# Graph network in four layers: two of eight groups of edges summed by a product of counts in the second layer

### What does this kernel compute?

```python
h = jnp.maximum(_layernorm(x, axis=-1), 0.0)
# _L1_gnn_ref(h, edge_index, W, b)
deg = jax.ops.segment_sum(ones, dst, num_segments=N)
dinv = jnp.where(deg > 0, jax.lax.rsqrt(deg), 0.0)
norm = dinv[src] * dinv[dst]
h = x @ W
msg = h[src] * norm[:, None]
agg = jax.ops.segment_sum(msg, dst, num_segments=N)
return jax.nn.relu(agg + b)            # the caller adds x
```

### Which lines change?

Of the groups 24 to 111, which now run in a loop of eight, the third and the fourth of each eight (together one pair, in slot 1 of `COUNT`) are no longer gathered. Their sum is the product of the pair's counts (49 tiles of nodes, float16) with three bf16 parts of `table1`, which are made once, during the first 21 groups, and held in SBUF: in the memory of `X` and in half of `HT`. `X` is stored in memory before the loop and loaded again behind it. ScalarE copies the product, and three transposes sum its parts into the windows of both groups. The gathers use three slots instead of four. `TURN` keeps one slot, and the pairs of slot 1, now two of four instead of one of four, are transposed only in the dense stage.

```diff
+EIGHTS = GROUPS // 8
+FIRST_DENSE = 3
+BY_PRODUCT = (2, 3)
+GATHERED = GROUPS - len(BY_PRODUCT) * (EIGHTS - FIRST_DENSE)
+SLOTS = 3
-LATE_TURNED = (3,)
+LATE_TURNED = (1, 3)
...
+        def over_eights(eng, body):
+            for c in range(8 * FIRST_DENSE):
+                body(AtEight(c // 8, c % 8, c))
+            with eng.Fori(FIRST_DENSE, EIGHTS) as v:
+                for r8 in range(8):
+                    body(AtEight(v, r8, None))
+            for c in range(8 * EIGHTS, GROUPS):
+                body(AtEight(c // 8, c % 8, c))
...
 # SyncE
+            def x_out(k, b, had):
+                sp.wait_ge(n1b["x"], k + 1)
+                sp.dma_start(node_rows(x_kept, k), chunk(X, k)).then_inc(x_in[0], 16)
+            over_chunks(sp, (0, counts1), (7, table1_out), (7, x_out))
...
+                if a.known == 8 * EIGHTS:
+                    sp.wait_ge(e1["agg"], 8 * EIGHTS - 4)
+                    for k in range(NCH):
+                        sp.dma_start(chunk(X, k), node_rows(x_kept, k)).then_inc(x_in[min(k + 1, NCH - 2)], 16)
...
 # GpSimd
             def gather1(a):
-                pool.wait_ge(e1["idx"], a.c + 1)
-                if a.had(4):
-                    pool.wait_ge(e1["agg"], a.c - 3)
+                if a.by_product:
+                    return
+                pool.wait_ge(e1["idx"], a.m + 1)
+                if a.had(SLOTS):
+                    pool.wait_ge(e1["agg"], a.c - a.to_slots_last + 1)
...
 # ScalarE, in copy_counts
+                if part_step(a, 0) is not None:
+                    high1(part_step(a, 0))
+                if part_step(a, 1) is not None:
+                    middle1(part_step(a, 1))
+                if a.known is None and a.r8 == 4:
+                    act.wait_ge(by_product["made"], a.eight - FIRST_DENSE + 1)
+                    fn(product_stage, PRODUCT, ACT.Copy).then_inc(by_product["copied"], 1)
...
 # VectorE, in edges1
+                if a.known is None and a.r8 == 5:
+                    add_window(e1, c - 3, True, SUM1[:, 0:W])
+                    add_window(e1, c - 2, True, SUM1[:, W:2 * W])
+                if a.had(1) and not (a.known is None and a.r8 in (3, 4)):
                     add_window(e1, c - 1, a.had(2), AGG1)
+                if a.had(1) and a.has(1) and not (a.known is None and a.r8 in (1, 2)):
+                    one_hot1(c + 1, other, 4 if a.known is None and a.r8 in (3, 4) else 2)
+                if part_step(a, 1) is not None:
+                    rest1(part_step(a, 1))
+                if part_step(a, 2) is not None:
+                    low1(part_step(a, 2))
...
 # TensorE
+            def product1(a):
+                pe.wait_ge(cb["copied"], len(PASSES) * a.c)
+                pe.wait_ge(p1["act"], 2 * NCH)
+                pe.wait_ge(p1["dve"], 2 * NCH)
+                pe.wait_ge(e1["added"], a.c - 2)
+                for t in range(NT):
+                    for first, end, moving in tile_parts1(t):
+                        last = mm(PRODUCT[:, first * F:end * F], COUNT[:, 1, t, :], moving, start=t == 0,
+                                  stop=t == NT - 1, skip_group_check=True)
+                last.then_inc(by_product["made"], 1)
+
+            def turn1_sum(a):
+                pe.wait_ge(by_product["copied"], a.eight - FIRST_DENSE + 1)
+                for i in range(3):
+                    last = mm(SUM1, product_stage[:, i * F:(i + 1) * F], ident[:, :], start=i == 0, stop=i == 2,
+                              is_transpose=True)
+                last.then_inc(e1["agg"], 2)
...
             def edges1(a):
                 build(a.c, a.b, a.had(1))
...
+                if a.r8 == 4:
+                    product1(a)
+                elif a.r8 == 5:
+                    turn1_sum(a)
+                if a.r8 not in (3, 4):
+                    aggregate1(AtEight(a.eight, a.r8 - 1, None) if a.r8 else AtEight(a.eight - 1, 7, None))
```

More of the change, by code:

```diff
@@ L51 @@
 PASS_BANKS = ((0, 1, 2), (3, 4), (0, 1))
+EIGHTS = GROUPS // 8
+FIRST_DENSE = 3
+BY_PRODUCT = (2, 3)
+BY_ROWS = [r for r in range(8) if r not in BY_PRODUCT]
+GATHERED = GROUPS - len(BY_PRODUCT) * (EIGHTS - FIRST_DENSE)
+SLOTS = 3
+IN_X = 32
 SPLIT = 4 * CH
-LATE_TURNED = (3,)
+LATE_TURNED = (1, 3)
 OUTSIDE = 12000.0
@@ L79, in has, with __init__, ahead_of_last @@
         return self.known is None or self.known + n < GROUPS
+class AtEight(At):
+    def __init__(self, v, r8, known):
+        c = 8 * v + r8 if known is None else known
+        super().__init__(c, r8 % 2, None, known, 2 * v + r8 // 4 if known is None else known // 4, r8 % 4)
+        self.eight, self.r8, self.by_product = v, r8, known is None and r8 in BY_PRODUCT
+        if self.by_product:
+            return
+        if known is None:
+            j = BY_ROWS.index(r8)
+            self.m = len(BY_ROWS) * v + (8 - len(BY_ROWS)) * FIRST_DENSE + j
+            self.slot, self.uses = j % SLOTS, 2 * v + 2 + j // SLOTS
+            self.to_next = 4 if r8 in (0, 1) else 2
+            self.to_slots_last = 5 if r8 in (4, 5, 6) else 3
+        else:
+            self.m = known if known < 8 * FIRST_DENSE else known - (GROUPS - GATHERED)
+            self.slot, self.uses = self.m % SLOTS, self.m // SLOTS
+            self.to_next, self.to_slots_last = 2, 3
+    def ahead_of_last(self, n):
+        return self.known is None or self.m + n < GATHERED
 class Steps:
@@ L127, in gnn_kernel @@
         table2 = dram("table2", (NP, F))
+        x_kept = dram("x_kept", (NP, F))
         parts2 = dram("parts2", (NPW, 3 * F), BF16)
@@ L199, in gnn_kernel @@
         ER, A1, A2, A3 = (tiled(i) for i in range(1, 5))
-        idx4, GA4 = idx + pair("idx_more", [LANES, TG], I32), GA + A3
+        idx_of, rows_of = idx + [sb("idx_more", [LANES, TG], I32)], GA + A3[:1]
+        product_stage = pooled(4)[1][:, 0:3 * F]
         DR = [ERf[b][0:W, :].bitcast(I32) for b in range(2)]
@@ L210, in gnn_kernel @@
         COUNT = H[:, :, :].rearrange("p t f -> p (t f)").bitcast(F16).rearrange("p (s h d) -> p s h d", s=2, d=LANES)
-        TURN = HT[:, :].bitcast(F16).rearrange("p (s h l) -> p s h l", s=2, l=LANES)
+        TURN = HT[:, 0:NP // 2].bitcast(F16).rearrange("p (h l) -> p h l", l=LANES)
+        in_x = X[:, :, :].rearrange("p t f -> p (t f)").bitcast(BF16)
+        in_ht = HT[:, NP // 2:NP].bitcast(BF16)
         CT = [POOLED[:, i * GE * 2:(i + 1) * GE * 2].bitcast(F16) for i in range(4)]
@@ L270, in gnn_kernel @@
         AGG, AGG1 = bank(6, F, W), bank(5, F, W)
+        PRODUCT, SUM1 = bank(5, LANES, 3 * F), bank(5, F, LANES)
         HIST = bank(6, NT, LANES, 128)
@@ L306, in gnn_kernel @@
         cb = sems("cb", "keyed built copied")
-        count_turned, count_stored = slot_sems("count_turned"), slot_sems("count_stored")
+        count_turned, count_stored = slot_sems("count_turned"), slot_sems("count_stored", 1)
         pair_in = slot_sems("pair_in", 4)
@@ L314, in gnn_kernel @@
         PASS = ((GROUPS + 1) // 2, GROUPS // 2)
-        gathered4 = gathered + slot_sems("gathered_more")
-        PASS4 = PASS + (0, 0)
-        FOURS = [(GROUPS - r + 3) // 4 for r in range(4)]
+        gathered1 = gathered + [sem("gathered_more")]
+        PASS1 = PASS + (0,)
+        USES = [(GATHERED - i + SLOTS - 1) // SLOTS for i in range(SLOTS)]
+        p1 = sems("p1", "loaded act dve")
+        by_product = sems("by_product", "made copied")
         SLOT_CHUNKS = ((NCH + 1) // 2, NCH // 2)
@@ L424, in over_groups, with parts1, tile_parts1, part_step @@
                 stage(NCH - 1, (NCH - 1) % 2, lambda n: NCH - 1 >= n)
[L426 to L434, removed]
+        def over_eights(eng, body):
[6 more added lines that the diff above has]
+                body(AtEight(c // 8, c % 8, c))
+        def parts1(k, i):
+            found = []
+            for a, z, at in ((0, IN_X, in_x), (IN_X, NT - 1, in_ht)):
+                first, end = max(a, k * CH), min(z, (k + 1) * CH)
+                if first < end:
+                    of = at[:, (first - a) * 3 * F:(end - a) * 3 * F].rearrange("p (t i f) -> p t i f", i=3, f=F)
+                    found.append((first - k * CH, end - k * CH, of[:, :, i, :]))
+            if k == NCH - 1:
+                last = in_x[:, (3 * IN_X + i) * F:(3 * IN_X + i + 1) * F] if i < 2 else in_ht[:, 3 * F * (NT - 1 - IN_X):]
+                found.append((CH - 1, CH, last[:, None, :]))
+            return found
+        def tile_parts1(t):
+            if t < IN_X:
+                return [(0, 3, in_x[:, t * 3 * F:(t + 1) * 3 * F])]
+            if t < NT - 1:
+                return [(0, 3, in_ht[:, (t - IN_X) * 3 * F:(t - IN_X + 1) * 3 * F])]
+            return [(0, 2, in_x[:, 3 * F * IN_X:]), (2, 3, in_ht[:, 3 * F * (NT - 1 - IN_X):])]
+        def part_step(a, step):
+            k, at = divmod(a.known, 3) if a.known is not None else (NCH, 0)
+            return k if k < NCH and at == step else None
         HALVES = ((0, SPLIT), (SPLIT, NT))
@@ L553, in table1_out @@
```

(124 more changed lines are left out.)

### Where does the old version spend its time?

How to read it: one execution, slowest core, us unless ns; L and a number is a source line. 1 busy time by engine, 2 the same in 40 slices (tenths; PEclk the granted TensorE clock), 3 DMA queues, 4 the chain that set the end, 5 groups by cost and what they waited for, 6 DMA issues and landing times.

```text
span 4113.5 us, 64238 instructions
## 1 busy us (share of the span) xinstructions
PE 2802.5 (68%) x19212; PEld 2199.6 (53%) x19212; DVE 1740.8 (42%) x4630; ACT 881.7 (21%) x1050; POOL 2515.8 (61%) x2590
## 2 busy tenths in 40 slices
PE   5878888888775777777777669999843434434434
PEld 4665666566645776666667644444533333333333
DVE  6444444444466776777777530000222222222222
ACT  3222222222224333333333320000121111111110
POOL 4777777777735777777777510000157777777775
PEclk8888988888887887787877779999955555555555
DMA  5443433344325998888888677778433333333332
GB/s 145 107 107 103 109 104 109 104 109 104 106 78 104 227 220 210 218 215 208 225 202 225 155 231 227 220 204 230 113 98 102 113 107 108 114 105 109 110 104 77
DMA packets 709978, 603.26 MB, mean 147 GB/s; under 512 B 437466, under 2 KB 632446, under 8 KB 702108
## 3 DMA queue, kind: packets, MB, share of 16 engines
q1 hardware_dynamic: 593852, 419.17, 39.2%
q0 software_dynamic: 79968, 163.93, 14.9%
q10 hardware_dynamic: 36096, 19.42, 1.6%
HBM read 382.08 MB, written 123.87 MB: 123 GB/s over the span
## 4 chain that ended last, share of the span: by engine, by line
POOL 41%; issue 22%; PE 19%; DMA 10%; DVE 4%; ACT 1%; POOLq 1%; DVEq 0%; SPq 0%; ACTq 0%; PEldq 0%
POOL GA L732 24%; PE PS L1860 12%; POOL GA L789 8%; POOL POOLED L789 8%; DMA GA<-src_table,idx 4%; DMA GA<-table,idx 4%; DMA HT<-H 1%; DVE POOLED L1528 1%; PE PS L1673 1%; PE PS L1597 1%; PE PS L1583 1%; PE PS L1618 1%; PE PS L1584 1%; POOL ln_root L722 1%; PE PS L1889 1%
## 5 line engine op out<-in xcount | busy, mean ns | idle before, releaser
L1618 PE MATMUL PS<-OH,POOLED 128*128 128x64 f32 x4158 | 719.7, 344 | 750.5 <-ACT POOLED L1037 636.6
L1618 PEld LDWEIGHTS PS<-OH,POOLED 128*128 128x128 f32 x4158 | 687.7, 257 | 784.9 <-ACT POOLED L1037 662.9
L732 POOL DMA_INDIRECT GA<-src_table,idx x833 | 791.7, 950 | 290.3 <-issue 255.1
L732 POOL DMA_INDIRECT GA<-table,idx x833 | 795.9, 955 | 270.4 <-issue 264.4
L1765 PE MATMUL PS<-POOLED,HLO 128*128 128x154 f16 (+5 forms) x5831 | 486.9, 251 | 44.7 <-ACT H L949 37.1
L949 ACT ACTIVATE H<-PS 128x1344 f16<-128x1344 f32 x357 | 361.8, 1040 | 674.8 <-PE PS L1765 640.2
L1765 PEld LDWEIGHTS PS<-POOLED,HLO 128*128 128x128 f16 x5831 | 450.2, 114 | 55.2 <-ACT H L949 46.1
L789 POOL DMA_INDIRECT GA<-table,idx x420 | 396.3, 944 | 135.9 <-issue 127.4
L1860 PE MATMUL PS<-POOLED 128*128 128x512 f16 (+1 forms) x2340 | 478.6, 368 | 0.0
L789 POOL DMA_INDIRECT POOLED<-table,idx_more x413 | 389.7, 944 | 125.9 <-issue 125.3
L1860 PEld LDWEIGHTS PS<-POOLED 128*128 128x128 bf16 x2340 | 222.1, 98 | 256.8 <-issue 2.9
(11 more groups left out here) (208 smaller groups left out, 3297.9 us busy)
## 6 DMA issues: line engine op xcount, KB each, us to landing
edge_counts<-HT SPq DMA_DIRECT2D x45, 1568.0 KB
POOLED<-edge_counts SPq DMA_DIRECT2D x45, 896.0 KB, 4.4
POOLED<-in_edge_attr SPq DMA_DIRECT2D x119, 256.0 KB
POOLED<-edge_counts SPq DMA_DIRECT2D x45, 672.0 KB, 3.9
POOLED<-in_dst_rows SPq DMA_DIRECT2D x118, 224.0 KB, 3.6
POOLED<-in_edge_attr_t SPq DMA_DIRECT2D x118, 224.0 KB
edge_counts<-H SPq DMA_DIRECT2D x15, 1568.0 KB
POOLED<-in_edge_attr SPq DMA_DIRECT2D x118, 192.0 KB
```

The source lines that it names most:

```text
L732: pool.indirect_dma_start(out=GA[b][:, g, :], out_offset=None, in_=table, in_offset=bass.IndirectOffsetOnAxis(ap=idx[b][:, g:g + 1], axis= ...
L1618: last = mm(agg, rows[:, g, :], OH[b][:, g, :], start=(g == 0), stop=(g == TG - 1))
```

### How long did it take before?

| | us |
|---|---|
| median of 3 runs | 4128.04 (4124.55 to 4130.88) |
| profiled execution, its own time | 4115.21 |
| its span | 4113.5 |
| TensorE busy | 2802.5 (68%) |
| GpSimd busy | 2515.8 (61%) |
| VectorE busy | 1740.8 (42%) |
| ScalarE busy | 881.7 (21%) |

### Did it help?

The kernel now needs 0.78% less time.

The changed kernel took 4094.11 us, median of 4 runs (4092.2 to 4102.17), against 4127.61 us before (4 runs). The ratio is 0.9922, with a 95% interval of 0.9905 to 0.994: 33.5 us faster, where 143 us were expected.

The account below looks back on a forecast made before the run. It took GpSimd's gathers to bound the kernel before, TensorE and VectorE after. From 4128 us: loop -143, last seven groups -10, first 24 groups +5, dense stage +5, giving 3985 us, range 3950 to 4040 us.

Parts of the forecast that it names:

- the 143 forecast: Loop of groups 24 to 111: about 13 us saved per eight groups, 11 times, about 143 us.
- GpSimd set the pace before, 8.71 us per group: Loop before the change: gathers bound it, seven per group at 1.244 us each, 8.71 us a group.
- After the change TensorE and VectorE set the pace, at 56 to 57 us per eight groups: Loop after the change: TensorE 56 us, VectorE about 57 us per eight groups, GpSimd 52.3 us, against 69.7 before.
- about 2 us of turning and waiting: TensorE's eight groups in the loop: allowance of about 2 us in the sum 51 - 5 + 8 + 2 = 56 us.
- The product costs about 8 us, less two aggregates, and partly stalls VectorE: TensorE in the loop: 49 times 0.161 us, 7.9 us, less two aggregates of 2.3 us each; part stalls VectorE.
- 6.4 us for an ordinary group: TensorE and VectorE in the 1800 to 1900 us row: 73% and 74% busy, 6.4 us of each group.
- Eleven eights gain alike: Loop: the saving of about 13 us per eight groups was multiplied by 11 to give 143 us.
- The first 24 groups lose 3 to 5 us: Groups before the loop: splitting and the third slot instead of four cost 3 to 5 us, being hidden under GpSimd.
- The last seven groups gain 10 us: Groups behind the loop: GpSimd leaves it up to three slots ahead of TensorE, shortening them by about 10 us.
- `X` goes out and back at no cost: Storing and reloading `X`: falls where the queues have room, with no time added in the sum.
- The dense stage loses 5 us to 30 more transposed blocks, at worst 162 us: Dense stage: 5 us allowed for 30 more half blocks; 162 us if each shows its whole 5.4 us.
- That rival: Dense stage can't hide the added turning: 162 us, ending at about 4147 us; chance of slower 0.04.

### Why was the prediction wrong?

The main cause of the small gain is the order of VectorE's work after a product. The two sums are added behind the keyed matrices of that group, and TensorE's next aggregate waits 5.9 us for them, once per eight groups. With the additions alone moved ahead of the keyed matrices, the kernel took 4042.9 us where the changed one takes 4094.1. That is about half of the 101 us that the loop fell short of the 143 forecast: the loop itself gained 48.6 us by it (725.0 to 676.4).

- **GpSimd set the pace before, 8.71 us per group.** Right: the loop took 69.8 us per eight groups, 8.72 each, and TensorE waited for gathered rows. After the change it waited 3.2 us for them in 600 us.
- **After the change TensorE and VectorE set the pace, at 56 to 57 us per eight groups.** This is the step that failed. The measured figure is 65.0 us. I took busy times and added "about 2 us of turning and waiting". That term was the error: the way from the product over ScalarE's copy, the three transposes and VectorE to the next aggregate is a chain inside one group. TensorE waits 5.9 us in it, then loses about 1.5 us in each of the next two pieces, which run at the lower clock (granted 0.50 in the aggregate), and VectorE waits 3.5 us. With the additions moved ahead, 4.3 of the 8 us came back (60.7 us per eight groups). The other 3.7 us stand mostly in the last group of the eight, which then takes 10.5 us where the first four take 5.9 to 7.0. VectorE is idle there for 3.8 to 4.6 us, at the turn of the loop, and waits for nothing that the profile shows. The forecast had no term for that, and its cause is open.
- **The product costs about 8 us, less two aggregates, and partly stalls VectorE.** The duration was right: 8.1 us. The 2.3 us for an aggregate is what TensorE was busy with one before (75.0 us for 32 of them). It is not 14 times 0.335 us, which would be 4.7: the records of passes overlap. In the changed kernel, one at full clock takes 1.70 to 1.77 us. With the product cut to one of 49 tiles the kernel took 4042.3 us, 52 less: 4.6 us of each eight groups was exposed, the rest ran under VectorE. This cost was in the forecast, the wait for the additions was not.
- **6.4 us for an ordinary group.** About right for the first four of the eight (6.3 to 6.7 us), too low on average. With the late addition and the product's passes both taken out, the eight groups still took 56.0 us, 7.0 each, and the kernel 3995.0 us. Much of it is at the end of the eight (10.0 us), where the loop turns and VectorE stands idle for 2.8 to 5.1 us without a wait that the profile shows. Sixteen groups to a turn of the loop, with the additions moved, didn't bring it back (4053.0 us against 4042.9): the turns were fewer, and the gaps there about 6 us.
- **Eleven eights gain alike.** The first gained nothing (75.1 us for 68.9). Its second and third groups took 9.4 and 13.4 us, for 6.3 and 6.7 later on, with waits of 3.0 and 5.0 us for gathered rows. The likely reason, not shown by a run, is that GpSimd is not yet ahead when the gathering of every group ends.
- **The first 24 groups lose 3 to 5 us.** They lost 18. I counted the splitting as engine work hidden under GpSimd, and missed that its load shares a queue with a wait for a transposition, and its copy shares ScalarE's order with the copies of counts. The Trainium skill says in "Perfetto Trace Analysis", Tensor Engine Instruction (MATMUL, LD_WEIGHTS), that ScalarE, VectorE and GpSimd are strict first in, first out. The trace agrees for ScalarE: its copy of counts started only behind the copy that had waited 13.8 us for the load, and TensorE waited 13.0 us for it. With the wait deferred by a group the first 24 groups took 211.1 us for 223.2, and the kernel 4081.6, 12.5 less. The other 6 us are not separated.
- **The last seven groups gain 10 us.** They gained 5.3 (50.5 to 45.2 us). In the other kernels with the product these groups took 46.4 to 51.1 us, so this gain is hardly clear of the scatter.
- **`X` goes out and back at no cost.** Right: from the last group to the first product of the dense stage it took 121.2 us for 120.8, and the edges began at 1289.5 us for 1291.5.
- **The dense stage loses 5 us to 30 more transposed blocks, at worst 162 us.** It lost nothing: 491.8 us against 493.4. DMA rose from 76% to 87% busy beside TensorE at 100%, and a transposed block took 5.1 us to land. That rival was rightly given a small chance.

With the additions moved and the wait deferred together, the kernel took 4028.8 us, inside the range that was forecast for the change. What keeps it from the forecast time of 3985 us is mostly the 60.5 us of its eight groups where 57 were expected, and the 69.6 us of the first eight.

### What carries over to other kernels?

When work is taken off the engine that sets the pace, busy times of the others bound the new pace only from below. Follow the new result from the instruction that makes it to the first one that needs it, engine by engine and in each engine's program order, before giving it a price. An in-order engine should do the short step that another one waits for ahead of its long private work: here, 0.4 us of additions behind 5.3 us of keyed matrices cost about 50 us in all. The same holds for a queue: a load that a compute engine waits for shouldn't stand behind a wait for something else.

### What did the runs show of the hardware?

- A wait of 5.9 us on TensorE cost more than itself. The granted clock was 0.50 in the aggregate behind it: the 14 passes of an aggregate took 3.22 us for 1.70, and the 35 of a build 3.89 for 2.33. Waits of up to 1.4 us ahead of the same aggregate left it at 1.75 us. The Trainium skill, "TensorE: Matmul & The Clock Gate", Part 1, gives the two levels as 1.2 and 2.4 GHz, and the trace agrees: the granted clock was 0.50 or 1.00, and at 0.50 the aggregate took 1.9 times as long.
- Gaps of 2 to 6 us appear at the turn of a large loop, in which an engine waits for nothing that the profile shows. With eight groups to a turn, VectorE had one at each turn and TensorE none. With sixteen, TensorE had one of about 6 us at each of four turns, and VectorE one at two of them and one of 3.8 us elsewhere. The instruction queues moved no packet in 560 us of the kernel before, whose loop has four groups to a turn and no such gap on these two engines, 46 packets with eight groups to a turn and 87 with sixteen. That points to instructions being fetched. The Trainium skill, "Runtime: NRT & Kernel Launch", Instruction fetch mechanics, says that each engine's instruction memory is small and is refilled in blocks of 16 KiB. The trace agrees for one of the two queues: it appears with sixteen groups to a turn, and its 51 packets moved 0.84 MB. No run here isolates the fetching as the cause.
- Transposing 30 more half blocks on their way in from memory cost a dense stage with TensorE at 100% no time, at a DMA share of 87%.
